# Attention scores on one core: exponentials two heads at a time, and one ring of three PSUM pairs

### What does this kernel compute?

```python
x = x + layernorm(attn(layernorm(x)))        # the block of the change
x = x + layernorm(ffn(layernorm(x)))         # SwiGLU, a Walsh-Hadamard transform, W2
x = x + layernorm(mix(layernorm(x)))         # a 256 x 256 decay matrix
x = x + layernorm(experts(layernorm(x)))     # 8 experts, all computed, weighted by a router

def attn(x):                                  # T = 2048, bf16
    q, k, v = x @ Wq + bq, x @ Wk + bk, x @ Wv + bv     # q, k rotated by position
    s = einsum("bikgd,bjkd->bkgij", q, k) * 16 ** -0.5  # 4 key heads, 4 query heads each
    s = where(j <= i, s, -big)
    p = softmax(s.astype(f32)).astype(bf16)
    return einsum("bkgij,bjkd->bikgd", p, v) @ Wo
```

### Which lines change?

One exponential takes two heads, 128x1024 from a whole PSUM pair into a `pexp` buffer of two heads (6 buffers of twice the size in place of 12). Maxima and exponentials draw their pairs from one ring of three in the order of the list (`score_no`): TensorE waits for whatever read the pair three places earlier, be it a maximum or an exponential. In the list one `exp` of two heads stands where the first of two stood, ahead of the maxima that stood between the two. The two heads of an instruction are now pr and pr+2, for the maxima too. Every matmul keeps its shape and their number is the same.

```diff
--- before.py
+++ after.py
@@ -61,7 +61,7 @@
 U32 = mybir.dt.uint32
 
 NS = NB * G
-PEXP = 12
+PEXP = 6
 SPLITS_BY_POOL = 6
 ROPE_AFTER = 2
 KEYS = 6
@@ -90,8 +90,8 @@
 def exp_tiles(s):
 
     qb, hs = s // G, heads_at_once(s)
-    return [(kt, h0 + r, max(kt - TB * qb, 0) * P)
-            for h0 in range(0, R, hs) for kt in range(TB * qb + TB) for r in range(hs)]
+    return [(kt, pr, max(kt - TB * qb, 0) * P)
+            for h in range(R // hs) for kt in range(TB * qb + TB) for pr in range(h, h + hs // 2)]
 
 
 def attention_plan():
@@ -128,7 +128,7 @@
     waiting = []
     for s in range(NS):
         qb, g = divmod(s, G)
-        n = len(exp_tiles(s)) // 2
+        n = len(exp_tiles(s))
         side = {}
 
         def at(i, *items):
@@ -179,14 +179,13 @@
             if i == 0:
                 while later:
                     plan.append(later.pop(0)[1])
-            plan.append(("exp", s, 2 * i))
+            plan.append(("exp", s, i))
             for item in later:
                 item[0] -= 1
             if s < NS - 2:
                 issue_maxima(begin[s + 1] + LEAD + (i + 1) * (begin[s + 2] - begin[s + 1]) // n)
             else:
                 issue_maxima(begin[NS - 1] + LEAD + (i + 1 + n * (s - NS + 2)) * len(max_tiles(NS - 1)) // LAST_PAIRS)
-            plan.append(("exp", s, 2 * i + 1))
             while later and later[0][0] <= 0:
                 plan.append(later.pop(0)[1])
             if (2 * i + 2) % heads_at_once(s) == 0:
@@ -323,7 +322,9 @@
     exp_no = index_of(plan1, ("exp",))
     misc_no = index_of(plan1 + LAST_BLOCK, ("xT", "qkv", "kT", "qT", "qmT", "oT", "aT", "y", "w2T", "x1T"))
     pv_no = index_of(plan1, ("pv",))
-    pv_of = [pv_no[("pv", s, i // heads_at_once(s))] for s in range(NS) for i in range(len(exp_tiles(s)))]
+    pv_of = [pv_no[("pv", s, 2 * i // heads_at_once(s))] for s in range(NS) for i in range(len(exp_tiles(s)))]
+    scores = [x for x in plan1 if x[0] in ("max", "exp")]
+    score_no = {it: i for i, it in enumerate(scores)}
     end_no = index_of(plan1, ("max_end",))
     last_max = [("max", s, len(max_tiles(s)) - 1) for s in range(NS)]
     last_exp = [("exp", s, len(exp_tiles(s)) - 1) for s in range(NS)]
@@ -422,7 +423,7 @@
                                 kz[:, b - 1, t // 2, B * (NB - 1) + D * (t % 2):B * (NB - 1) + D * (t % 2 + 1)])
         qtok = [sb(r2, f"qtok{i}", [P, TB, G * R * HP], BF16) for i in range(2)]
         v = sb(r2, "v", [P, NT, G * HP], BF16)
-        pexp = [sb(r2, f"pexp{i}", [P, B], BF16) for i in range(PEXP)]
+        pexp = [sb(r2, f"pexp{i}", [P, 2, B], BF16) for i in range(PEXP)]
         qt = [sb(r2, f"qt{i}", [P, B], BF16) for i in range(2)]
         qmt = [sb(r2, f"qmt{i}", [P, B], BF16) for i in range(2)]
         osb = [sb(r2, f"osb{i}", [P, B], F32) for i in range(2)]
@@ -739,14 +740,14 @@
                     s, i = it[1:]
                     t, pr, c, w = max_tiles(s)[i]
                     dve.wait_ge(S["max_full"], max_no[it] + 1)
-                    nc.vector.tensor_reduce(pmax[s % 2][:, R * t + 2 * pr:R * t + 2 * pr + 2, c],
-                                            pair[max_no[it] % 2][:, :, 0:w], AX.X, ALU.max
+                    nc.vector.tensor_reduce(pmax[s % 2][:, R * t + pr:R * t + pr + 3:2, c],
+                                            pair[score_no[it] % 3][:, :, 0:w], AX.X, ALU.max
                                             ).then_inc(S["max_read"], 1)
                 elif kind == "max_end":
                     s, h = it[1:]
                     qb, g = divmod(s, G)
                     hs = heads_at_once(s)
-                    some = slice(hs * h, hs * (h + 1))
+                    some = slice(0, R) if hs == R else slice(h, h + 3, 2)
 
                     dve.wait_ge(S["max_read"], max_no[("max", s, len(max_tiles(s)) * hs * (h + 1) // R - 1)] + 1)
                     if h:
@@ -754,7 +755,7 @@
                     link(nc.vector.tensor_reduce(
                         negm[:, :, some], pmax[s % 2][:].rearrange("p (t r) c -> p t r c", t=TB)[:, :, some, 0:qb + 1],
                         AX.X, ALU.max, negate=True))
-                    q = qtok[qb % 2][:].rearrange("p t (h d) -> p t h d", d=HP)[:, :, R * g + hs * h:, :][:, :, 0:hs, :]
+                    q = qtok[qb % 2][:].rearrange("p t (h d) -> p t h d", d=HP)[:, :, R * g:R * g + R, :][:, :, some, :]
                     link(nc.vector.tensor_copy(q[:, :, :, DH], negm[:, :, some]))
                     nc.vector.tensor_tensor(q[:, :, :, DH + 1], negm[:, :, some], q[:, :, :, DH], ALU.subtract
                                             ).then_inc(S["negmax_ready"], 1)
@@ -818,7 +819,7 @@
                     act.wait_ge(S["exp_full"], n + 1)
                     if n >= PEXP:
                         act.wait_ge(S["pv_done"], pv_of[n - PEXP] + 1)
-                    nc.scalar.activation(pexp[n % PEXP][:, c0:B], pair[2][:, n % 2, c0:B], ACT.Exp,
+                    nc.scalar.activation(pexp[n % PEXP][:, :, c0:B], pair[score_no[it] % 3][:, :, c0:B], ACT.Exp,
                                          scale=DH ** -0.5).then_inc(S["exp_done"], 1)
                 elif kind == "o_evac":
                     s = it[1]
@@ -848,6 +849,17 @@
 
         def tensor_stage1(pe, items):
             mm = nc.tensor.matmul
+
+            def score_pair(it):
+
+                k = score_no[it]
+                if k >= 3:
+                    was = scores[k - 3]
+                    if was[0] == "max":
+                        pe.wait_ge(S["max_read"], max_no[was] + 1)
+                    else:
+                        pe.wait_ge(S["exp_done"], exp_no[was] + 1)
+                return pair[k % 3]
 
             def misc_turn(it):
 
@@ -909,13 +921,10 @@
                             pe.wait_ge(S["kz_first"], 16 * R)
                         else:
                             pe.wait_ge(S["kz_loaded"], 16 * R * (qb + 1))
-                    n = max_no[it]
-                    if n >= 2:
-                        pe.wait_ge(S["max_read"], n - 1)
-                    ps = pair[n % 2]
+                    ps = score_pair(it)
                     diag = c == qb
                     for j in range(2):
-                        m = mm(ps[:, j, 0:w], qt[s % 2][:, P * t:P * (t + 1)], kz[:, g, 2 * pr + j, B * c:B * c + w],
+                        m = mm(ps[:, j, 0:w], qt[s % 2][:, P * t:P * (t + 1)], kz[:, g, pr + 2 * j, B * c:B * c + w],
                                start=True, stop=not diag)
                         if diag:
                             m = mm(ps[:, j, w - P:w], ident_b[:], mask_q[:], start=False, stop=True)
@@ -923,32 +932,33 @@
                 elif kind == "exp":
                     s, i = it[1:]
                     qb, g = divmod(s, G)
-                    kt, r, c0 = exp_tiles(s)[i]
-                    n = exp_no[it]
-                    half = r // heads_at_once(s)
-                    if kt == 0 and r % heads_at_once(s) == 0:
+                    kt, pr, c0 = exp_tiles(s)[i]
+                    half = pr if heads_at_once(s) < R else 0
+                    if kt == 0 and pr == half:
                         pe.wait_ge(S["misc_drained"], misc_no[("qmT", s, half)] + 1)
-                    if n >= 2:
-                        pe.wait_ge(S["exp_done"], n - 1)
-                    ps = pair[2][:, n % 2, c0:B]
+                    ps = score_pair(it)
                     diag = kt >= TB * qb
-                    m = mm(ps, kz[:, g, r, P * kt:P * (kt + 1)], qmt[(s + half) % 2][:, c0:B],
-                           start=True, stop=not diag)
-                    if diag:
-                        m = mm(ps[:, 0:P], ident_b[:], mask_k[:], start=False, stop=True)
+                    for j in range(2):
+                        m = mm(ps[:, j, c0:B], kz[:, g, pr + 2 * j, P * kt:P * (kt + 1)], qmt[(s + half) % 2][:, c0:B],
+                               start=True, stop=not diag)
+                        if diag:
+                            m = mm(ps[:, j, c0:c0 + P], ident_b[:], mask_k[:], start=False, stop=True)
                     m.then_inc(S["exp_full"], 1)
                 elif kind == "pv":
                     s, j = it[1:]
                     qb, g = divmod(s, G)
                     hs = heads_at_once(s)
-                    tiles = exp_tiles(s)[hs * j:hs * (j + 1)]
-                    n = exp_no[("exp", s, hs * j)]
-                    pe.wait_ge(S["exp_done"], n + hs)
+                    tiles = exp_tiles(s)[hs // 2 * j:hs // 2 * (j + 1)]
+                    n = exp_no[("exp", s, hs // 2 * j)]
+                    pe.wait_ge(S["exp_done"], n + hs // 2)
                     if j == 0 and s:
                         pe.wait_ge(S["o_evac"], s)
-                    for k, (kt, r, c0) in enumerate(tiles):
-                        m = mm(o_ps[HP * r:HP * (r + 1), c0:B], v[:, kt, HP * g:HP * (g + 1)],
-                               pexp[(n + k) % PEXP][:, c0:B], start=(kt == 0), stop=(kt == TB * qb + TB - 1))
```

(6 more changed lines are left out.)

### Where does the old version spend its time?

One profiled execution on the slowest core, in us unless ns is written; L12 is line 12 of the kernel. 1 busy time (PEld: TensorE's weight loads), 2 busy tenths in 40 slices (PEclk: granted clock), 3 DMA queues, 4 the chain that ended last, 5 costly groups with the idle time before them and its releaser, 6 DMA issues.

```text
span 941.2 us, 13347 instructions
## 1 busy us (share of the span) xinstructions
PE 823.2 (87%) x4689; PEld 515.4 (55%) x4740; DVE 631.3 (67%) x1150; ACT 557.7 (59%) x1047; POOL 406.3 (43%) x445
## 2 busy tenths in 40 slices
PE   1477799889888989999988998989989999999994
PEld 0244344434333333433325876768768778778883
DVE  7877888888888989999704566576774474462211
ACT  1156498769878779899895455545533443443322
POOL 6101759105930304000002566357656665756763
PEclk9689899999999999999999999999999999999998
DMA  3001000200001000000000000013111011011000
GB/s 96 23 1 24 13 34 1 68 1 1 3 22 46 1 1 1 25 22 1 1 1 1 23 23 24 21 59 108 60 46 45 23 46 46 23 46 45 23 0 22
DMA packets 20306, 25.18 MB, mean 27 GB/s; under 512 B 2800, under 2 KB 18672, under 8 KB 19216
## 3 DMA queue, kind: packets, MB, share of 16 engines
q1 hardware_dynamic: 20240, 24.34, 8.2%
HBM read 20.07 MB, written 2.16 MB: 24 GB/s over the span
## 4 chain that ended last, share of the span: by engine, by line
PE 54%; DVE 27%; ACT 8%; issue 6%; POOL 4%; DMA 1%; SPq 0%; ACTq 0%; POOLq 0%; DVEq 0%
DVE pmax L742 12%; PE pair L935 10%; PE pair L918 8%; PE pair L1426 4%; PE pair L1427 4%; PE pair L1428 4%; PE tail L950 3%; PE pair L1389 3%; ACT pexp L821 3%; PE pair L1390 3%; PE pair L1391 3%; PE pair L1420 2%; PE pair L1421 2%; DVE dtmp L692 1%; POOL act L1136 1%
## 5 line engine op out<-in xcount | busy, mean ns | idle before, releaser
L821 ACT ACTIVATE pexp<-pair 128x512 bf16<-128x512 f32 (+3 forms) x640 | 322.5, 534 | 80.8 <-PE pair L938 55.0
L742 DVE TENSOR_REDUCE pmax<-pair 128x2 f32<-128x1024 f32 (+3 forms) x320 | 327.4, 1060 | 57.1 <-PE pair L918 36.9
L935 PE MATMUL pair<-qmt,kz 128*128 128x512 bf16 (+3 forms) x611 | 212.0, 355 | 14.9 <-ACT pexp L821 8.3
L918 PE MATMUL pair<-kz,qt 128*128 128x512 bf16 (+3 forms) x618 | 177.2, 357 | 34.0 <-DVE pmax L742 25.5
L1263 DVE TENSOR_TENSOR act<-act,pair 128x512 f32<-128x512 f32 x96 | 65.8, 686 | 189.5 <-ACT act L1176 189.4
L1107 POOL TENSOR_TENSOR hid<-act,hid 128x512 fp32r<-128x512 f32 x96 | 125.5, 1308 | 136.3 <-ACT hid L1148 136.3
L1148 ACT ACTIVATE hid<-act 128x512 fp32r<-128x512 f32 x96 | 60.5, 630 | 142.9 <-POOL act L1136 120.6
L935 PEld LDWEIGHTS pair<-qmt,kz 128*128 128x128 bf16 x640 | 62.4, 98 | 128.6 <-ACT pexp L821 93.1
L640 POOL TENSOR_TENSOR sdb<-veb,half 128x4 bf16<-128x4 bf16 x12 | 12.4, 1032 | 225.1 <-DVE veb L684 225.1
L1136 POOL TENSOR_TENSOR act<-act,wb 128x512 f32<-128x512 f32 x64 | 88.4, 1381 | 46.7 <-DVE act L1263 46.7
L918 PEld LDWEIGHTS pair<-kz,qt 128*128 128x128 bf16 x640 | 58.6, 100 | 80.0 <-DVE pmax L742 45.1
(11 more groups left out here) (199 smaller groups left out, 1390.7 us busy)
## 6 DMA issues: line engine op xcount, KB each, us to landing
wb<-router_rows SPq DMA_DIRECT2D x8, 1024.0 KB, 4.6
stage<-in_wg SPq DMA_DIRECT2D x8, 256.0 KB, 2.7
stage<-in_wu SPq DMA_DIRECT2D x8, 256.0 KB, 3.0
stage<-in_wd SPq DMA_DIRECT2D x8, 256.0 KB, 5.1
out_x<-x SPq DMA_DIRECT2D x4, 512.0 KB, 2.9
kz<-kstack SPq DMA_DIRECT2D x12, 128.0 KB, 2.4
x<-in_x SPq DMA_DIRECT2D x4, 256.0 KB, 3.3
stage<-in_w1t SPq DMA_DIRECT2D x2, 512.0 KB, 4.0
```

The source lines that it names most:

```text
L742: nc.vector.tensor_reduce(pmax[s % 2][:, R * t + 2 * pr:R * t + 2 * pr + 2, c], pair[max_no[it] % 2][:, :, 0:w], AX.X, ALU.max).then_inc(S ...
L821: nc.scalar.activation(pexp[n % PEXP][:, c0:B], pair[2][:, n % 2, c0:B], ACT.Exp, scale=DH ** -0.5).then_inc(S["exp_done"], 1)
L918: m = mm(ps[:, j, 0:w], qt[s % 2][:, P * t:P * (t + 1)], kz[:, g, 2 * pr + j, B * c:B * c + w], start=True, stop=not diag)
L935: m = mm(ps, kz[:, g, r, P * kt:P * (kt + 1)], qmt[(s + half) % 2][:, c0:B], start=True, stop=not diag)
```

### What were the times without the change?

| | |
|---|---|
| time, median of 3 runs | 946.86 us (944.85 to 947.2) |
| profiled execution, span from the first to the last instruction | 941.2 us |
| busy over the span: TensorE, VectorE, ScalarE, GpSimd | 823.2, 631.3, 557.7, 406.3 us |
| `exp`, ScalarE, L821, 640 instructions from 46.2 to 498.9 us | 322.5 us |
| `max`, VectorE, L742, 320 instructions from 36.3 to 466.8 us | 327.4 us |
| scores for `exp`, TensorE, L935 | 212.0 us |
| scores for `max`, TensorE, L918 | 177.2 us |

### Faster or slower?

The kernel now needs 1.2% more time.

The changed kernel took 956.85 us (median; 954.63 to 959.34), the kernel before 946.02 us beside it: slower, ratio 1.0119 with a 95% interval of 1.0099 to 1.014. The profiled execution took 954.63 us, with a span of 952.8 us against 941.2.

A forecast was written before the change was run, and what follows sets the result against it. It took no engine as saturated throughout the attention, with ScalarE alone setting the pace in the tail. Savings of 4.6 us there and 9 us of VectorE's idle time, together about 14 us, gave 933 us, range 915 to 958.

The forecast's parts named there:

- The sum: Whole kernel: 4.6 us in the tail plus 9 us of VectorE's idle time, together about 14 us faster.
- a fifth of its idle time: Attention before 467 us: VectorE idles some 50 us in 400; shorter ScalarE stalls give back about 9 us.
- 0.17 us a pair: Exponentials on ScalarE: one of 1,024 columns takes 1,030 ns where two of 512 took 1,198.
- The tail after the last maximum: From 467 to 500 us ScalarE alone sets the pace: about 27 pairs at 0.17 us, about 4.6 us saved.
- The way to slower that it named: Shared ring: exponentials' scores take freed pairs first; VectorE idles 0.1 us more at 320 maxima, about 974 us.

### Why was the prediction wrong?

It said 933 us (915 to 958), faster with a chance of 0.68; the kernel took 956.85 us against 946.02, 1.2% slower. The range held the time, the direction was wrong.

**The step that failed.** The sum took 9 us off because shorter stalls of ScalarE would give VectorE back a fifth of its idle time, and it put the ring and the new order of TensorE's work at nothing. ScalarE's exponentials did become shorter, but VectorE got nothing back: its last maximum started 11.7 us later (478.5 us, it was 466.8).

**The main cause: what TensorE must do to feed the wide exponential costs more than the exponential saves.** Both heads' scores have to be made one behind the other, ahead of the maxima that stood between them, and they draw their pairs from one ring with the maxima. With this order and this ring, but the exponentials left at 512 columns, the kernel took 961.42 us, 16.7 more than the 944.70 of the kernel before beside it. Joining the exponentials on top of that gave back only about 5 us (956.85 us, 10.8 above the 946.02 beside it). The order alone, without ring and joined exponentials, took 957.33 us, 12.6 more.

**What the order does.** It packs a maximum's scores and the product with V into one gap between exponentials, and ScalarE runs dry: four exponentials in 2.16 us, then 0.49 us idle, so that four come every 2.65 us where they came every 2.39 in the kernel before. The changed kernel shows the same pattern, four heads every 2.59 us with 0.65 idle. With the exponentials cut to 128 columns of each head, so that ScalarE has time to spare, the same order cost 1.4 us (925.38 against 923.94). The prediction did not cost the order.

**What the ring does.** Before, maxima had two pairs and exponentials two banks of their own. In the ring the scores of an exponential wait until VectorE has read a maximum (60.1 us before their weight loads from 60 to 467 us, none before), and the next maximum's scores stand behind them; the scores of a maximum wait for ScalarE likewise (53.9 us, none before). With the exponentials cut and the order the same, the changed kernel took 936.91 us where banks of one's own took 925.38: 11.5 us, which are the ring's together with the joining and the new pairing of the heads, shares that were not measured one by one. At one and the same place of a late step VectorE waits 0.20 us in the kernel before, 0.60 us in the changed one with ScalarE cut, because the pair that a maximum frees goes to an exponential's scores first, and 0.69 us in the changed one. With the product with V moved ahead of the maxima, the changed kernel went to 968.63 us: the scores of exponentials waited longer for VectorE (79.2 us), those of maxima less for ScalarE (22.1 us), and the product itself 24.1 us for ScalarE where it had been 4.2. This fits a pace that VectorE's chain sets; that ScalarE's chain costs nothing in the changed kernel is not shown.

**What became of the relief of ScalarE.** Making the exponentials cheap takes 20 us from the changed kernel (956.85 to 936.91) and 21 us from the kernel before (944.70 to 923.94), so the wide exponential left ScalarE's share of the time about where it was. That its order spent again what merging had saved is the reading that fits these runs; it was not measured in the whole changed kernel.

**A term that was mis-sized.** 0.17 us a pair came from the durations of single instructions, 2 x 599 ns against an extrapolated 1,030. The duration was right, 1,024 ns measured. But exponentials one behind the other overlap: four of 512 columns took 2.16 us, 1.08 a pair, and two of 1,024 took 1.94 us, 0.97 each. The saving is 0.11 us a pair. The tail after the last maximum, where ScalarE does set the pace, got 2.7 us shorter (32.1 to 29.4), about what 24 whole pairs at 0.11 us make; the prediction had 27 pairs at 0.17, 4.6 us. The Trainium skill, "ScalarE: Activation LUTs", in the section "What ACT_TABLE_LOAD costs", gives 186 ns + 0.833 ns a column for an instruction with immediate scale and bias, and about 93 ns by which instructions one behind the other overlap. The traces agree within 20 ns: 599 and 1,024 ns against 612 and 1,039 by that line, and 2 x 1.024 - 1.94 = 0.11 us of overlap.

**The way to slower that it named.** The ring, with an exponential's scores taking a pair that a maximum frees and the next maximum's scores behind them, was the prediction's strongest way to slower. It is what happened. Its price, 0.1 us at each of 320 maxima, was too high by a factor of three: VectorE's idle time before its maxima rose from 57.1 to 66.9 us over the whole kernel, 0.03 us a maximum. Slower had a chance of 0.23 in all. That the range held the time is owed to its width: the sum had neither the order nor the ring in it. The kernel's four pairs are all taken, three by scores and one by the product with V and smaller work; the Trainium skill, "Trainium Kernel Development and Optimization", section "Best Practices", says that consistent bubbles can mean that SBUF or PSUM ran out. The trace agrees only in part: a wait of 0.69 us stands at that place in two diagonals in a row (before the maxima at 403.75 and 409.49 us), but the kernel before had the same four pairs and waited 0.20 there. What changed is who shares them.

**What stays open.** The two waits could not be taken away one at a time with ScalarE at its full work; that needs a fourth pair for scores, and the kernel's fourth is `tail`. How the loss splits between order and ring in the whole changed kernel is therefore not known, and the two do not add: the order's 12.6 us are measured without the ring, the ring's 11.5 us with ScalarE cut, and with whole exponentials of 512 columns the ring added only 4.1 us to the order. The ring with the old order took 987.11 us, through a stall of its own, and prices nothing. An exponential of two heads on one pair of its own, beside two for the maxima, was not tried, nor was the new pairing of the heads alone.

### What carries over to other kernels?

When one in-order engine fills buffers for two others, read for each fill whose reading frees its buffer, and what stands behind it in the order. Buffers shared by two readers make each reader wait for the other: what one frees goes to the other's fill, and its own next fill comes behind (here 0.49 us after the maximum's end in place of 0.05). And a larger instruction saves its fixed cost only if the producer can feed it: the price of the order that it needs is to be put beside the saving, and the saving is to be taken from instructions that run back to back, not from single durations.

### What did the hardware show beyond that?

Exponentials on ScalarE overlap at their ends: single ones are recorded with 599 ns (512 columns) and 1,024 ns (1,024 columns), but four back to back took 2.16 us and two took 1.94 us, 0.08 to 0.11 us less at each seam. Adding up durations overstates what the engine needs.
